# A decoder layer on eight cores: batch 1's attention product in three fp32r passes, and new orders on all engines

### Which function is being tuned?

```python
# 1: gated recurrence over the 256 positions
r, f, c = silu(x @ Wr), sigmoid(x @ Wf), silu(x @ Wc)
h = scan(f * h_prev + (1 - f) * c)
x = x + r * rmsnorm(h, ln_scale) @ Wo
# 2: attention over the 512 columns, latent size 128
theta, phi, g = theta_w @ ctx + theta_b, phi_w @ xn + phi_b, g_w @ xn + g_b
p = softmax(theta^T phi)                  # 512 x 512 for each batch
t = p @ g^T                               # probabilities times values
h = relu((t - mean(t)) * rsqrt(var(t) + eps) * ln_gamma + ln_beta)
x = x + out_w @ h + out_b + ctx
# 3: ternary weights: clip(round(w / mean|w|), -1, 1)
x = x + layernorm(xn) @ w_q^T + bias
```

### What does the change do?

Three things. In batch 1 the values and the turned probabilities are written by ScalarE as fp32r high parts into weight tiles that are no longer needed; VectorE makes the low parts (one operation for the values, four for the probabilities); and TensorE multiplies in three passes. `turn_prob` and `score_upper` of batch 1 get a wait on the new low parts, since they reuse the same PSUM banks. And the lists of calls of GpSimd, ScalarE, TensorE and VectorE are put in another order from start to end; the calls themselves are the same apart from the new ones.

```diff
+    SPLIT = (1,)
+    TURNED = (F, O)
+        gx_hi = lambda b: w_hi[SPENT[b]][:, 2, :]
+        gx_low = lambda b: w_lo[SPENT[b]][:, 2, :]
@@ ScalarE
-                act.activation(flat(B[b].gx[:, :, :]), g_bank(b)[:, :], ACT.Copy).then_inc(done[b].proj, 1)
+                values_out = gx_hi(b) if b in SPLIT else flat(B[b].gx[:, :, :])
+                act.activation(values_out, g_bank(b)[:, :], ACT.Copy).then_inc(done[b].proj, 1)
...
-                act.activation(B[b].pt[:, j, :], turned_p(b, j)[:, :], ACT.Copy).then_inc(done[b].pt, 1)
+                turned_out = w_hi[TURNED[b]][:, j, :] if b in SPLIT else B[b].pt[:, j, :]
+                act.activation(turned_out, turned_p(b, j)[:, :], ACT.Copy).then_inc(done[b].pt, 1)
@@ TensorE
+            def attend_hi(b, j):
+                if j == 0:
+                    pe.wait_ge(done[b].exp, KT)
+                    pe.wait_ge(done[b].gx_lo, 1)
+                pe.wait_ge(done[b].pt, j + 1)
+                cut, turned = slice(j * L, (j + 1) * L), w_hi[TURNED[b]][:, j, :]
+                pe.matmul(av(b)[:, :], gx_hi(b)[:, cut], turned, start=(j == 0), stop=False)
+                pe.matmul(av(b)[:, :], gx_low(b)[:, cut], turned, start=False, stop=False)
+            def attend_lo(b, j):
+                pe.wait_ge(done[b].pt_lo, j + 1)
+                mm = pe.matmul(av(b)[:, :], gx_hi(b)[:, j * L:(j + 1) * L], w_lo[TURNED[b]][:, j, :], start=False,
+                               stop=(j == KT - 1))
+                mm.then_inc(done[b].av, 1)
@@ VectorE
+            def gx_rest(b):
+                dve.wait_ge(done[b].proj, 4)
+                dve.tensor_tensor(gx_low(b), g_bank(b)[:, :], f32(gx_hi(b)), ALU.subtract).then_inc(done[b].gx_lo, 1)
+            def pt_rest(b, j):
+                dve.wait_ge(done[b].pt, j + 1)
+                dve.tensor_tensor(w_lo[TURNED[b]][:, j, :], turned_p(b, j)[:, :], f32(w_hi[TURNED[b]][:, j, :]), ALU.subtract)\
+                   .then_inc(done[b].pt_lo, 1)
@@ VectorE's list, start of the kernel
+            norm(0, 0, LN1)
             w_low(F, 0)
-            norm(0, 0, LN1)
             norm(0, 1, LN1)
             w_low(F, 1)
+            xt_low(0, 0)
             w_low(F, 2)
+            xt_low(0, 1)
             w_low(F, 3)
-            xt_low(0, 0)
-            xt_low(0, 1)
@@ VectorE's list, the scan of batch 1
-            rh_product(0, 0)
-            rh_product(0, 1)
-            rh_product(0, 2)
-            rh_product(0, 3)
             up_blocks(1, 1)
             left_blocks(1, 1)
             up_blocks(1, 2)
             left_blocks(1, 2)
             up_blocks(1, 3)
+            rh_product(0, 0)
+            rh_product(0, 1)
@@ TensorE's list, batch 1's products
-            turn_prob(1, 2)
-            turn_prob(1, 3)
             t_mean(0)
-            attend(1, 0)
+            turn_prob(1, 2)
             t_second(0)
-            attend(1, 1)
-            attend(1, 2)
-            attend(1, 3)
+            attend_hi(1, 0)
+            attend_hi(1, 1)
+            turn_prob(1, 3)
+            attend_lo(1, 0)
+            attend_hi(1, 2)
+            attend_lo(1, 1)
+            attend_hi(1, 3)
+            attend_lo(1, 2)
+            attend_lo(1, 3)
@@ VectorE's list beside it
             t_stats(0)
+            pt_rest(1, 0)
             t_square(0)
             t_shift(0)
             t_gamma(0)
             t_var(0)
+            pt_rest(1, 1)
+            pt_rest(1, 2)
             t_norm(0)
+            pt_rest(1, 3)
             relu(0)
             t_stats(1)
@@ TensorE's list, the end
             turn_z(0, 0)
-            feed_upper(0, 0)
             attn_out(1, 0)
             attn_out(1, 1)
             turn_z(0, 1)
-            feed_lower(0, 0)
+            feed_upper(0, 0)
             feed_upper(0, 1)
```

More of the change, by code:

```diff
@@ L31 @@
 SIGNALS = ("raw mv ve rstd norm res xt_mm xt_hi xt_lo f_mm c_mm r_mm tanh_f f ff c "
-           "g_step g_right g_left prod h r rh rh_hi rh_lo sq hsum sum_mm m_ve mix th_mm ph_mm g_mm proj low ph_lo score nmax exp rinv prob prob_odd turn pt av "
+           "g_step g_right g_left prod h r rh rh_hi rh_lo sq hsum sum_mm m_ve mix th_mm ph_mm g_mm proj low ph_lo score nmax exp rinv prob prob_odd turn pt pt_lo gx_lo av "
            "t_step t_aff relu out cx fin z_t z_hi z_lo feed").split()
@@ L357, in _ @@
             rstd(1, LN1)
+            w_low(R, 0)
             forget_pairs(0, 0)
@@ L361, in _ @@
             forget_blocks(0, 3)
+            beta_rows(0)
             forget_blocks(0, 4)
             forget_blocks(0, 5)
+            beta_rows(1)
             forget_blocks(0, 6)
             forget_blocks(0, 7)
-            w_low(R, 0)
+            theta_weights_low()
             w_low(R, 1)
+            w_low(O, 0)
+            beta_rows(2)
             forget_pairs(1, 0)
@@ L373, in _ @@
             forget_blocks(1, 5)
+            ctx_low(0)
             forget_blocks(1, 6)
             forget_blocks(1, 7)
-            theta_weights_low()
-            ctx_low(0)
-            w_low(O, 0)
             w_low(O, 1)
[L380 to L383, removed]
             sum_tiles(0)
+            ctx_low(1)
             rh_low(0, 0)
@@ L387, in _ @@
             m_rstd(0)
-            ctx_low(1)
-            beta_low()
-            theta_low(0)
+            beta_rows(3)
             sum_tiles(1)
             ctx_plus(0, 0)
-            ctx_plus(0, 1)
+            theta_low(0)
             rstd(0, LN2)
             m_rstd(1)
-            theta_low(1)
-            ctx_plus(1, 0)
+            beta_low()
+            ctx_plus(0, 1)
             is_below(0)
             rstd(1, LN2)
-            ctx_plus(1, 1)
             is_below(1)
+            theta_low(1)
             is_below(2)
             is_below(3)
+            ctx_plus(1, 0)
+            ctx_plus(1, 1)
             t_rstd(0)
             t_rstd(1)
+            fin_sum(0, 0)
             rstd(0, LN3)
-            fin_sum(0, 0)
             fin_sum(0, 1)
@@ L532, in _ @@
             w_high(F, 1)
+            xt_high(0, 0)
             w_high(F, 2)
+            xt_high(0, 1)
             w_high(F, 3)
-            xt_high(0, 0)
-            xt_high(0, 1)
             w_high(C, 0)
             w_high(C, 1)
[L539 to L542, removed]
+            w_high(R, 0)
             xt_high(1, 0)
             xt_high(1, 1)
+            tanh_f(0, 0)
+            tanh_f(0, 1)
             candidate(0, 0)
-            w_high(R, 0)
+            forget(0, 0)
+            forget(0, 1)
             candidate(0, 1)
             w_high(R, 1)
+            theta_high()
             tanh_f(1, 0)
             forget(1, 0)
+            w_high(O, 0)
             tanh_f(1, 1)
             forget(1, 1)
-            theta_high()
             ctx_high(0)
             candidate(1, 0)
+            ctx_high(1)
+            w_high(O, 1)
             candidate(1, 1)
-            w_high(O, 0)
-            w_high(O, 1)
+            square_h(0, 0)
             read_gate(0, 0)
+            square_h(0, 1)
+            sum_abs()
+            rh_high(0, 0)
             read_gate(0, 1)
[L561 to L564, removed]
+            read_gate(1, 0)
             rh_high(0, 1)
-            sum_abs()
-            read_gate(1, 0)
+            square_h(1, 0)
             read_gate(1, 1)
-            beta_high()
-            theta_out(0)
-            square_h(1, 0)
             square_h(1, 1)
             rh_high(1, 0)
+            theta_out(0)
+            beta_high()
             rh_high(1, 1)
-            theta_out(1)
             phi_out(0)
             g_out(0)
+            theta_out(1)
             exp(0, 0)
             exp(0, 1)
+            phi_out(1)
             exp(0, 2)
-            phi_out(1)
             exp(0, 3)
@@ L585, in _ @@
             g_out(1)
+            pt_copy(0, 0)
             exp(1, 0)
-            pt_copy(0, 0)
             exp(1, 1)
             pt_copy(0, 1)
+            exp(1, 2)
             pt_copy(0, 2)
-            exp(1, 2)
             pt_copy(0, 3)
+            scale_prob(1, 0)
             exp(1, 3)
-            scale_prob(1, 0)
             scale_prob(1, 2)
@@ L599, in _ @@
             pt_copy(1, 3)
+            z_high(0, 0)
             square_z(0, 0)
             square_z(0, 1)
-            z_high(0, 0)
             z_high(0, 1)
             square_z(1, 0)
+            z_high(1, 0)
             square_z(1, 1)
-            z_high(1, 0)
             z_high(1, 1)
@@ L727, in score_upper @@
                     pe.wait_ge(done[b].proj, 4)
+                    if b in SPLIT:
+                        pe.wait_ge(done[b].gx_lo, 1)
                 cut = slice(k * P, (k + 1) * P)
@@ L741, in turn_prob @@
                     pe.wait_ge(done[b].pt, 1)
+                    if b in SPLIT:
+                        pe.wait_ge(done[b].pt_lo, 1)
                 for k in range(KT):
@@ L828, in _ @@
             forget_gate(0, 3)
+            transpose_x(1, 0)
+            transpose_x(1, 1)
             candidate(0, 0)
```

(139 more changed lines are left out.)

### What did one profiled run look like?

How to read it: one execution, slowest core, us unless ns; L and a number is a source line. 1 busy time by engine, 2 the same in 40 slices (tenths; PEclk the granted TensorE clock), 3 DMA queues, 4 the chain that set the end, 5 groups by cost and what they waited for, 6 DMA issues and landing times.

```text
span 114.3 us, 1808 instructions; the slowest of 8 cores (111.8 to 114.3 us)
## 1 busy us (share of the span) xinstructions
PE 100.3 (88%) x586; PEld 82.9 (73%) x586; DVE 84.0 (74%) x225; ACT 54.4 (48%) x95; POOL 60.8 (53%) x67
## 2 busy tenths in 40 slices
PE   2920799999999999999999999989999999499960
PEld 2910689999999999999877878648857548256740
DVE  0026993807798895399899979799884579999950
ACT  5002853528547272797447102669997205218200
POOL 4002005253983899995899999965500200958200
PEclk9995557999999999999999999999999999999999
DMA  2899999999974100000000000000000000000242
GB/s 60 91 148 349 260 251 321 322 331 254 274 254 178 43 0 0 0 0 6 0 0 3 3 0 6 0 0 3 0 0 0 0 0 0 0 0 6 92 184 92
DMA packets 3465, 10.08 MB, mean 88 GB/s; under 512 B 512, under 2 KB 512, under 8 KB 3200
## 3 DMA queue, kind: packets, MB, share of 16 engines
q1 hardware_dynamic: 3456, 9.97, 30.7%
HBM read 8.92 MB, written 1.05 MB: 87 GB/s over the span
## 4 chain that ended last, share of the span: by engine, by line
PE 52%; DVE 26%; DMA 7%; POOL 6%; issue 3%; ACT 2%; SPq 1%; DVEq 0%; POOLq 0%
DMA raw_a<-wf_dram 7%; PE tree L754 6%; PE bank L639 6%; PE bank L635 5%; PE bank L637 5%; PE tree L639 3%; PE tree L637 3%; PE tree L635 3%; PE bank L745 2%; DVE wf_lo L960 2%; DVE xn L953 2%; PE tree L705 2%; PE bank L801 2%; POOL small L267 2%; DVE r L1072 2%
## 5 line engine op out<-in xcount | busy, mean ns | idle before, releaser
L267 POOL TENSOR_TENSOR small<-small,minus_half 128x2 f32<-128x2 f32 x6 | 5.7, 951 | 15.4 <-DVE small L943 14.5
L929 DVE BATCH_NORM_STATS2 small<-x 128x6 f32<-128x512 f32 x8 | 5.2, 678 | 8.0 <-DMA x<-x_dram 8.0
L639 PE MATMUL bank<-x_lo,wf_hi 128*128 128x256 f32 x32 | 10.0, 312 | 0.2 <-DVE x_lo L984 0.2
L635 PE MATMUL bank<-x_hi,wf_hi 128*128 128x256 f32 x32 | 10.1, 317 | 0.0
L637 PE MATMUL bank<-x_hi,wf_lo 128*128 128x256 f32 x32 | 9.9, 308 | 0.0
L635 PE MATMUL tree<-x_hi,wc_hi 128*128 128x256 f32 x32 | 9.1, 285 | 0.0
L635 PE MATMUL bank<-x_hi,wr_hi 128*128 128x256 f32 x32 | 9.1, 285 | 0.0
L639 PE MATMUL bank<-x_lo,wr_hi 128*128 128x256 f32 x32 | 9.1, 283 | 0.0
L639 PE MATMUL tree<-x_lo,wc_hi 128*128 128x256 f32 x32 | 9.0, 282 | 0.0
L637 PE MATMUL tree<-x_hi,wc_lo 128*128 128x256 f32 x32 | 9.0, 281 | 0.0
L637 PE MATMUL bank<-x_hi,wr_lo 128*128 128x256 f32 x32 | 9.0, 280 | 0.0
(11 more groups left out here) (192 smaller groups left out, 333.2 us busy)
## 6 DMA issues: line engine op xcount, KB each, us to landing
x<-x_dram SPq DMA_DIRECT2D x4, 256.0 KB, 7.5
raw_a<-wf_dram SPq DMA_DIRECT2D x4, 256.0 KB, 8.8
raw_b<-wc_dram SPq DMA_DIRECT2D x2, 512.0 KB, 9.6
prob<-wr_dram SPq DMA_DIRECT2D x2, 512.0 KB, 12.6
ctx<-ctx_dram SPq DMA_DIRECT2D x2, 512.0 KB, 16.6
raw_a<-wo_dram SPq DMA_DIRECT2D x2, 512.0 KB, 17.3
raw_b<-wq_dram SPq DMA_DIRECT2D x1, 1024.0 KB, 16.2
lt<-lt_dram SPq DMA_DIRECT2D x1, 1024.0 KB, 18.3
```

The costliest lines, as they stand in the source:

```text
L267: pool.tensor_tensor(B[b].rstd, B[b].ve, minus_half[:, :], ALU.pow).then_inc(done[b].rstd, 1)
L635: pe.matmul(out, w_hi[m][:, k, cut], B[b].x_hi[:, k, :], start=(k == 0), stop=False)
L639: mm = pe.matmul(out, w_hi[m][:, k, cut], B[b].x_lo[:, k, :], start=False, stop=(k == KT - 1))
L929: dve.bn_stats(B[b].raw[:, s, :], B[b].x[:, s, :]).then_inc(done[b].raw, 1)
```

### What were the times without the change?

| | |
|---|---|
| median of 3 runs | 116.83 us (116.04 to 117.76) |
| the profiled execution | 116.15 us, span 114.3 us on the slowest core (111.8 to 114.3) |
| TensorE, matmul | 100.3 us busy, 88% of the span |
| TensorE, weight load | 82.9 us, 73% |
| VectorE | 84.0 us, 74% |
| GpSimd | 60.8 us, 53% |
| ScalarE | 54.4 us, 48% |
| chain that ended last | PE 52%, DVE 26%, DMA 7%, POOL 6%, ScalarE 2% |

### What happened to the run time?

New time over old: 0.969, so faster.

| | before | after |
|---|---|---|
| median | 116.72 us of 4 runs (116.04 to 117.76) | 113.12 us of 4 runs (112.97 to 113.71) |
| ratio | | 0.969, 95% interval 0.961 to 0.977 |
| the profiled execution, span on the slowest core | 116.15 us, 114.3 us | 112.97 us, 111.1 us |

What follows compares the result with a forecast made beforehand. TensorE was taken to bound the kernel from first gate to last product; 0.7 start, 0.78 middle and 0.68 less 0.3 products gave 1.86 us off 116.83, so 115.0, lowered to 114.8 us for an earlier full clock, range 112.8 to 117.0.

Steps and rivals of the forecast that it cites:

- the case that it held likeliest, within 2%: Whole kernel: time stays within 2% of the kernel before, chance 0.49, against 0.42 for faster and 0.09 for slower.
- The tail, counted as nothing: Tail: the 1.39 us relu should come earlier and shorten, but a feed product comes behind it; nothing counted.
- The middle, 0.78 us: Between 46.4 and 74.6 us: TensorE busy 27.42 of 28.20 us, so savings elsewhere can only fill 0.78 us.
- The products, 0.68 us less 0.3: Batch 1's probabilities and values: twelve passes, 2.76 us, replace eight half-passes, 3.44 us; 0.3 us charged for subtractions.
- the 0.3 us charged for the five subtractions: VectorE, 3.4 us in all: most fits beside TensorE; the last is forced between batch 0's attention norm and relu.
- the slow case of 118.8 us: All five subtractions, 3.4 us, delay batch 1's statistics; the rest gains 0.74 us, products 0.68; slower had chance 0.09.
- The start, 0.7 us: Before the first gate: interleaving norms and weight low parts lets it start on half its operands, saving 0.7 us.
- The 0.2 us that the prediction added for an earlier full clock: Start: an earlier start brings the full clock sooner, taking the forecast from 115.0 to 114.8 us.
- VectorE's 3.04 us of idle time ahead of the read-gate products: Before the read-gate products: the new order fills this idle time with batch 1's scan, worth little by itself.

Runs made afterwards that it cites:

- second trace: The kernel after, unchanged, run again beside the kernel before on another chip: 112.77 us beside 117.11, ratio 0.968.
- first four experiments: Edits of the kernel after on one chip: native products 118.0 us, old tail 118.1, bias sum early in the new tail 120.03, old start 117.35.
- first comparison: The whole change against the kernel before, four runs each: 113.12 us beside 116.72, ratio 0.969.

### Why was the prediction right, and which of its terms were not?

The prediction was 114.8 us, most likely within 2%; the kernel took 113.12 us, inside the range of 112.8 to 117.0 and near its edge. Direction and main mechanism were right: TensorE bounds this kernel, and new orders help by what they take from its waits. The sizes were not. The sum was 1.86 us and the measured gain 3.6: the terms for the middle and the tail were too small by 2.2 us together, and the term for the products was too large by 0.5, which hid part of it. That the time still fell into the range is owed to the range's width; no term of the prediction led to 113, and the case that it held likeliest, within 2%, did not come.

The main cause is the orders. They take waits from TensorE in the middle and bring batch 1's relu forward in the tail: from the first read gate to the end of the last residual the kernel needs 67.92 us instead of 70.78 (medians of the cores, and 67.92 again in a second trace), with -0.72 us up to batch 0's phi, -1.05 from there to its attention statistics and -1.25 in the tail. The stretch of the split products itself grew by 0.16 us. Taken out of the new kernel, the split cost 0.65 us there, so by difference the orders give some 2.2 of these 2.86 us. For the tail a run with the old order shows this; for the middle it rests on the stretches and on waits that are gone from the rows, as no run put the old middle back into the new kernel.

- **The tail, counted as nothing: this step failed.** The prediction saw the relu of 1.39 us shorten, but reckoned that a feed product losing its place in an idle stretch of TensorE would use that up; it put no price on either. The tail fell from 18.47 to 17.22 us. With the old tail alone put back into the new kernel it grew by 1.33 us. The cause is in part GpSimd: when in the old kernel its sums were only held until the relu was done, the relu fell to 0.43 us and the time by 0.7% (interval 0.2 to 1.2%), of which 0.41 us show in the tail's length. The rest of the 1.25 us belongs to the new order as a whole and was not taken apart further. Part of it may lie in the three norms behind the relu, whose rows went from 1.15, 1.15 and 1.17 us beside GpSimd's sums to 0.74 and 0.75.
- **The middle, 0.78 us: mis-sized.** It was read from TensorE's busy time, which is 27.42 of 28.20 us. Measured from the first read gate to batch 0's statistics it was 1.77 us. Matmul records overlap (0.39 us long, 0.23 apart), so a pause in the issue of 0.65 us ahead of batch 1's phi shows as 0.49 us of idle time, and pauses under 0.16 us show as none. Another wait stood ahead of batch 1's theta product, for a read-gate product of VectorE: 0.34 us idle in the records, none in the new order. That such a pause counts in full was shown by accident: with two calls swapped in the old kernel, the way from batch 0's phi to batch 1's became 0.79 us longer, and the way to the end 0.79 us longer.
- **The products, 0.68 us less 0.3: too small for the split, wrong for the stretch.** With native products under the new orders the stretch took 6.71 us on the cores at full clock, beside 6.05 with the split: 0.65 us, subtractions included. So the 0.3 us charged for the five subtractions did not show, and the slow case of 118.8 us, in which they hold up batch 1's statistics, did not come near. But with native products both times the new order takes 6.71 us for what the old one did in 5.89. It puts the means of batch 0 ahead of two of batch 1's turned blocks, where TensorE stands idle for 0.33 us until VectorE has the statistics; the rest was not taken apart. So the stretch ends 0.16 us longer than of old, split and all. What the split is worth in the old order was not run.
- **The start, 0.7 us: not settled.** The first read gate comes 0.39 us earlier; the way to it from the first weights was 29.92, 30.86 and 29.89 us in three traces with the old start and 29.59 and 30.17 in two with the new one, so the scatter of the loads is as large as the effect. The 0.2 us that the prediction added for an earlier full clock does not show either: over the cores the half clock ended at 15.2 to 18.8 us before and at 15.0 to 18.1 after. Putting the old start back alone gave 117.35 us on a chip where the new kernel was not measured.

That VectorE's 3.04 us of idle time ahead of the read-gate products would be worth little by itself holds as far as it goes: the stretch that they lie in, up to batch 0's phi, became 0.72 us shorter in all, the wait ahead of batch 1's theta product included.

Holding back GpSimd works because its sums stretch operations of VectorE that run beside them from SBUF (in these traces the relu from 0.43 to 1.39 us, a norm from 0.74 to as much as 1.49), and leave one that reads PSUM at 0.74. Why they do is not shown by a run. The Trainium skill, page "SBUF — State Buffer", section "Who interferes with whom", calls the pair of ports that the two engines share an exclusive lock, held by whichever starts first for a whole instruction. The rows agree in the main: with VectorE's bias sum, which releases GpSimd's sums, moved ahead of the relu, the relu begins at 99.90 us beside a sum that ends at 100.99, and is done at 101.27, 0.28 us behind it; alone it takes 0.43.

### What carries over to other kernels?

Where one engine is busy nearly throughout, measure its pauses by the distance between its starts, at each wait, since overlapping records hide a part of each (here up to 0.16 us); the one pause on the last chain that was lengthened here counted in full. An operation on GpSimd that is off the chain is not free while VectorE does a short step of the chain from SBUF: place its release behind that step, and then look at what it meets instead. Here the next norms grew, and only half of the gain reached the end. In a list that runs in order, moving one call forward helps only if nothing that stands between it and its user waits for what was moved back.

### What did the runs show of the hardware that was not expected?

A long wait of TensorE cost more than itself. With the bias sum, which releases GpSimd's sums, moved ahead of the relu, TensorE was idle for 2.41 us, and on core 0 the projections behind it took 1.99 and 1.90 us instead of 1.13 and 1.02; the granted clock fell with it (stretches with length, busy times of the engines, then the clock):

```profile
93.00:100.00 7.00, 5.68 (x25) 3.45 (x23) 6.19 (x19) 1.04 (x2) 1.20 (x2) 1.00 0.00 0
100.00:105.00 5.00, 3.67 (x6) 1.50 (x7) 2.70 (x4) 0.95 (x4) 0.99 (x1) 0.66 0.00 0
```

The rows are of core 0. The second is a mean of both levels: from 101.8 to 104.4 us the clock was 0.50, the half level, 1.2 GHz. The wait was 2.41 to 2.42 us on the cores, the clock over the tail 0.92 on each, and the tail 3.8 us longer from moving one operation of 0.69 us: the second projection begins 2.1 us later, and the rest, 1.7 us, is what a clock of 0.92 takes from 21 us. The old order of the tail, with two pauses of TensorE under 1 us each, kept a clock of 1.00. The Trainium skill, page "TensorE: Matmul & The Clock Gate", Part 1, describes a gate that sets the clock by how busy the engine has been lately, full or half; the rows here agree with these two levels.

The chip of the first four experiments granted all cores 0.81 to 0.84 in the dense gates between 26 and 36 us, where both kernels had 1.00 on the chip of the first comparison (the new kernel with native products in batch 1, same columns):

```profile
26.00:36.00 10.00, 10.00 (x77) 10.00 (x76) 8.21 (x34) 6.03 (x10) 8.86 (x13) 0.81 0.86 306
```

The medians of the kernels derived from the new one were 117.35 us and more there, beside 117.87 for the kernel before, and they were granted less: about 0.91 over the span, where the kernel before had about 0.93. So a kernel with fewer waits may have to give part of its gain back on such a chip; the new kernel itself was not run on it. The 3% hold where both kernels were measured, at a clock of about 0.965.
